# The edge network's loop written out: 32 batches in a row, with constants in every wait

## The chip, the core and the metric

One Trainium2 chip, one of its cores. The metric is the device time of one launch in microseconds. The engines are TensorE (PE; its weight loads are listed apart as PEld), VectorE (DVE), ScalarE (ACT), GpSimd (POOL) and SyncE (SP). Each runs its own list of instructions; they meet only by semaphores.

## What is computed

Four graph layers over 512 nodes with 512 features and 8192 edges. The change touches the last layer's edge network:

```
edge_feat = concatenate([x[src], x[dst], edge_attr])
h = mish(edge_feat @ W1 + b1)                  # 8192 x 512
messages = mish(h @ W2 + b2)                   # 8192 x 512
agg = segment_sum(messages, dst)               # 512 x 512
```

with mish(x) = x * tanh(softplus(x)).

## The kernel before

`edge_mlp` splits the first product by its inputs: x @ W1 is computed once for the nodes as two tables (xa_dram with the bias, xb_dram), and the edge attributes' share lies ready in ec_dram. An edge's row is then the ec row plus two gathered table rows, which GpSimd adds by indirect DMA (L1679 from xa_dram, L1688 from xb_dram) into a buffer g. There are 64 tiles of 128 edges in NB = 32 batches of B = 2 tiles; g has G = 4 buffers. SyncE refills a buffer from ec_dram (L1670) once the batch in it has been used; semaphore `h` tells it.

The batches pass through four stages that overlap: in round k, `mish1` works on batch k + 2, `second` (the W2 product) on batch k + 1, `mish2` on batch k, and `sum` on batch k - 1.

- ScalarE computes tanh(softplus(x)) as sigmoid, arctan and sine. Sigmoid and arctan share a table, sine has another, so each round has two table loads (ACT_TABLE_LOAD): one ahead of the sigmoid of x2 (L1780, stage `mish2`), one ahead of the sine (L1799). Between them lie the copy of hh (L1785), the sigmoid of g (L1791) and the arctans (L1793, L1796); behind them the second sine (L1802).
- VectorE, in order: x2 of tile 0 (L1720), the product that ends mish1 (L1728, which releases `h`), two one-hot matrices (L1732), x2 of tile 1 (L1720), the high and low parts of the transposed `h` (L1740, L1743), the product that ends mish2 (L1750, releases `m`), and its high and low parts (L1752, L1754).
- TensorE: 24 matmuls with W2 (L143, stage `second`; three products for each pair of high and low parts), 8 transposes (L1832), 16 matmuls with the one-hots (L1844, stage `sum`), which add into the same four banks of PSUM in all rounds.

The helper `rounds` (L1637 on) calls one body for each k from -2 to 32. Rounds 2 to 29, in which all stages are on, are a hardware loop on each of the three engines: seven passes of four rounds, written out four times in the loop's body. A semaphore is waited for at a count that grows with k, given as `at(a, c)` = a * k + c; in the loop it depends on the loop's register, so its value is computed by register instructions. The column of dst_f for the one-hots is found in the same way. The first waits of a round on ScalarE are

```
act.wait_ge(sem["x2"], at(B, B))
if k >= 2:
    act.wait_ge(sem["m"], at(1, -1))
act.activation(q2[:, r], x2[:, r], ACT.Sigmoid, scale=-1.0).then_inc(sem["q2"], 1)
```

The table loads are not in the source; the build puts them ahead of the activation that needs them, and it decides which waits hang on which instruction.

Of the kernel before, what the change touches and what calls it, by code (L numbers as in the profile page):

```python
# [1593 lines left out]
def edge_mlp(cx, st):  # L1594
# [8 lines left out]
    B, G = 2, 4  # L1603
    NB = ET // B
# [17 lines left out]
    oh = cx.sb("oh3", [P, 2, B, N], F32R, tmp)  # L1622
# [11 lines left out]

    SPAN = {"mish1": (-2, NB - 3), "second": (-1, NB - 2), "mish2": (0, NB - 1), "sum": (1, NB)}

    def rounds(engine, body):  # L1637

        first, last = 2, NB - 3
        assert (last - first + 1) % G == 0  # L1640

        def plain(k):
            body(k, k % 2, lambda a, c: a * k + c, {s for s, (lo, hi) in SPAN.items() if lo <= k <= hi})

        for k in range(-2, first):
            plain(k)
        with engine.Fori(0, (last - first + 1) // G) as j:
            for k0 in range(first, first + G):
                body(k0, k0 % 2, lambda a, c, k0=k0: j * (G * a) + (a * k0 + c), set(SPAN))
        for k in range(last + 1, NB + 1):  # L1650
            plain(k)

    @block.sync
    def _(sp):
# [37 lines left out]
    @block.vector  # L1692
    def _(dve):
        split.vector(dve, 0, CT)
        for c in range(1, CT, 2):
            dve.tensor_copy(cx.xT[:, c, :], ps[:, c, :]).then_inc(sem["xT"], 1)
        split.vector(dve, CT, CT + 2)
        dve.wait_ge(sem["small"], 32)
        for n in range(NT):
            dve.wait_ge(sem["mm"], n + 1)  # L1700
            dve.tensor_tensor(tables[:, 0, n, :], ps[:, 4 + n, :], b1[:], ALU.add).then_inc(sem["out"], 1)
        split.vector(dve, CT + 2, 2 * CT)
        for n in range(NT):
            dve.wait_ge(sem["mm"], NT + n + 1)
            dve.tensor_copy(tables[:, 1, n, :], ps[:, n, :]).then_inc(sem["out"], 1)
        split.vector(dve, 2 * CT, 3 * CT)
        dve.wait_ge(sem["wh"], 1)
        dve.tensor_tensor(W2l[:], W2f, W2h[:].bitcast(F32), ALU.subtract).then_inc(sem["wl"], 1)
        for c in range(CT):
            dve.wait_ge(sem["mm"], 2 * NT + c + 1)  # L1710
            dve.tensor_copy(cx.xT[:, c, :], ps[:, 4 + c, :]).then_inc(sem["xw"], 1)
        dve.sem_inc(sem["sum"], 2)

        def body(k, r, at, on):

            def second_out(u):
                dve.wait_ge(sem["w2"], at(B, B + u + 1))
                if k >= 1 and u == 0:
                    dve.wait_ge(sem["m"], at(1, 0))
                dve.tensor_tensor(x2[:, 1 - r, u, :], ps[:, 2 + u, :], b2[:], ALU.add).then_inc(sem["x2"], 1)  # L1720

            if "second" in on:
                second_out(0)
            if "mish1" in on:
                dve.wait_ge(sem["t1"], at(1, 3))
                if k >= -1:
                    dve.wait_ge(sem["tr"], at(B, 2 * B))
                dve.tensor_tensor(f[:, 0], g[:, (k + 2) % G], q1[:], ALU.mult).then_inc(sem["h"], 1)  # L1728
            if "mish2" in on:
                dve.wait_ge(sem["sum"], at(1, 1))  # L1730
                for u in range(B):
                    dve.tensor_scalar(oh[:, r, u, :], cx.iota_h[:], cx.dst_f[:, bass.ds(at(B, u), 1)],  # L1732
                                      None, ALU.is_equal).then_inc(sem["oh"], 1)
            if "second" in on:
                second_out(1)
            if "mish1" in on:
                if k >= 0:
                    dve.wait_ge(sem["w2"], at(B, B))
                dve.wait_ge(sem["tr"], at(B, 2 * B + 1))
                dve.tensor_copy(hh[:, r, 0].rearrange("p c e -> p (c e)"), ps[:, 0, :]).then_inc(sem["hh0"], 1)  # L1740
                for u in range(B):
                    dve.wait_ge(sem[f"hh{u}"], at(1, 3))
                    dve.tensor_tensor(hl[:, r, u].rearrange("p c e -> p (c e)"), ps[:, u, :],  # L1743
                                      hh[:, r, u].rearrange("p c e -> p (c e)").bitcast(F32), ALU.subtract
                                      ).then_inc(sem[f"hl{u}"], 1)
            if "mish2" in on:
                dve.wait_ge(sem["t2"], at(1, 1))
                if k >= 1:
                    dve.wait_ge(sem["ml"], at(1, 0))
                dve.tensor_tensor(f[:, 1], x2[:, r], q2[:, r], ALU.mult).then_inc(sem["m"], 1)  # L1750
                dve.wait_ge(sem["m"], at(1, 1))
                dve.tensor_copy(mh[:, r], f[:, 1]).then_inc(sem["mh"], 1)  # L1752
                dve.wait_ge(sem["mh"], at(1, 1))
                dve.tensor_tensor(ml[:, r], f[:, 1], mh[:, r].bitcast(F32), ALU.subtract).then_inc(sem["ml"], 1)  # L1754

        rounds(dve, body)

    @block.scalar
    def _(act):
        act.wait_ge(st["s_xT3"], CT)  # L1760
        act.wait_ge(st["s_w6"], 16)
        split.scalar(act, 0, CT)
        for c in range(0, CT, 2):
            act.wait_ge(split.s_low, 2 * (c + 1))
            act.activation(cx.xT[:, c, :], ps[:, c, :], ACT.Copy).then_inc(sem["xT"], 1)
        act.wait_ge(sem["xT"], CT)
        split.scalar(act, CT, 2 * CT)
        act.wait_ge(st["s_w3x"], 16)
        split.scalar(act, 2 * CT, 3 * CT)
        act.wait_ge(st["s_w7"], 16)  # L1770
        act.activation(W2h[:], W2f, ACT.Copy).then_inc(sem["wh"], 1)

        def body(k, r, at, on):

            own = (k + 2) % G
            if "mish2" in on:
# [4 lines that stand above are left out]
            if "second" in on:  # L1781
                act.wait_ge(sem["tr"], at(B, 2 * B))
                if k >= 1:
                    act.wait_ge(sem["w2"], at(B, 0))
                act.activation(hh[:, 1 - r, 1].rearrange("p c e -> p (c e)"), ps[:, 1, :], ACT.Copy  # L1785
                               ).then_inc(sem["hh1"], 1)
            if "mish1" in on:
                act.wait_ge(s_b[own], at(B * 16 // G, 48 - 8 * own))
                if k >= -1:
                    act.wait_ge(sem["h"], at(1, 2))  # L1790
                act.activation(q1[:], g[:, own], ACT.Sigmoid, scale=-1.0).then_inc(sem["q1"], 1)  # L1791
                act.wait_ge(sem["q1"], at(1, 3))
                act.activation(q1[:], q1[:], ACT.Arctan).then_inc(sem["a1"], 1)  # L1793
            if "mish2" in on:
                act.wait_ge(sem["q2"], at(1, 1))
                act.activation(q2[:, r], q2[:, r], ACT.Arctan).then_inc(sem["a2"], 1)  # L1796
            if "mish1" in on:
                act.wait_ge(sem["a1"], at(1, 3))
                act.activation(q1[:], q1[:], ACT.Sin, bias=cx.half_pi[:], scale=-2.0).then_inc(sem["t1"], 1)  # L1799
            if "mish2" in on:  # L1800
                act.wait_ge(sem["a2"], at(1, 1))
                act.activation(q2[:, r], q2[:, r], ACT.Sin, bias=cx.half_pi[:], scale=-2.0).then_inc(sem["t2"], 1)  # L1802

        rounds(act, body)

    @block.tensor
    def _(pe):
# [7 lines left out]
        def body(k, r, at, on):  # L1815
# [18 lines left out]
            if "sum" in on:  # L1834
# [10 lines left out]
                                          start=False, stop=False)  # L1845
                m.then_inc(sem["sum"], 1)

        rounds(pe, body)
        for c in range(CT):
            pe.matmul(ps[:, 4 + c, :], cx.zero_r[:, 0:P], cx.zero_r[:], start=False, stop=True)  # L1850

# [189 lines left out]
```

## Time and profile before

| what | value |
|---|---|
| median of 3 runs | 1141.8 us (1140.42 to 1144.08) |
| the profiled execution's own time | 1137.51 us |
| its span, first to last instruction | 1135.4 us |
| mean granted TensorE clock | 0.934 |
| busy, whole span | PE 961.8, DVE 755.4, ACT 626.6, POOL 436.9 us |
| busy, 742 to 1076 us (the rounds) | PE 317.7, DVE 263.5, ACT 290.1, POOL 192.9 of 334.0 us |

Times in the trace count from the first instruction. A matmul's record is longer than its share of a pipelined row of matmuls: L143 starts every 0.23 us and each is shown with 0.39. A wait is idle time of the engine ahead of an instruction, with what ended it.

### The profile page before, as it was taken

Reading aid. Unit: us, or ns where it says so; the run is one execution under the profiler, and the core shown is the slowest. Engines: PE = TensorE matmul, PEld = TensorE weight load, DVE = VectorE, ACT = ScalarE, POOL = GpSimd, SP = SyncE. Lnnn points to the kernel's source line nnn. Section 1 sums busy time; section 2 is a strip of 40 time slices with the busy share of each in tenths; the row PEclk is TensorE's granted clock in tenths of the full one; section 3 lists DMA queues with packets and bytes.
Section 4 is the critical chain, followed back from the end, with each engine's and each line's share of the span. In section 5 each row is a group of like instructions: output and inputs, shape, how many; then the busy total and the mean of one; then the engine's idle time right before and its main releaser. Section 6 shows DMA issues by size and latency. Waiting matters only on the chain. (4 is left out here: it accounts for less than half of the span.)

```text
span 1135.4 us, 12960 instructions
## 1 busy us (share of the span) xinstructions
PE 961.8 (85%) x4365; PEld 744.8 (66%) x4365; DVE 755.4 (67%) x1471; ACT 626.6 (55%) x818; POOL 436.9 (38%) x360
## 2 busy tenths in 40 slices
PE   2968878799779788898887989789999999999963
PEld 2745366555457667777766767567877877787742
DVE  7575964565366578448856555568788788787756
ACT  2473365211035346543743443589888888888651
POOL 5774777777300000000000000775766766662010
PEclk8998988799899997999998998899999999999987
DMA  6167246866410060010022305899987887783011
GB/s 221 41 254 298 72 143 234 318 196 190 118 69 1 8 252 1 2 37 1 1 72 88 100 1 204 156 170 207 171 157 130 158 160 132 149 166 55 1 28 38
DMA packets 60848, 136.29 MB, mean 120 GB/s; under 512 B 17280, under 2 KB 17280, under 8 KB 58112
## 3 DMA queue, kind: packets, MB, share of 16 engines
q0 software_dynamic: 28320, 52.54, 25.2%
q1 hardware_dynamic: 29840, 77.89, 19.4%
q10 hardware_dynamic: 2640, 5.24, 1.3%
q8 instruction: 27, 0.44, 0.2%
q14 instruction: 21, 0.17, 0.1%
HBM read 105.60 MB, written 30.05 MB: 119 GB/s over the span
## 5 line engine op out<-in xcount | busy, mean ns | idle before, releaser
L1679 POOL DMA_INDIRECT wB<-xa_dram,src_i x64 | 114.0, 1781 | 493.6 <-DMA xa_dram<-xab 412.4
L193 PE MATMUL ps<-parts 128*128 128x512 f32 x792 | 189.0, 399 | 24.2 <-DVE parts L180 22.5
L193 PEld LDWEIGHTS ps<-parts 128*128 128x128 f32 x792 | 151.1, 193 | 62.5 <-DVE parts L180 16.8
L1844 PE MATMUL ps<-oh,m_hl 128*128 128x512 f32 x512 | 124.8, 396 | 1.1 <-DVE m_hl L1754 1.1
L1688 POOL DMA_INDIRECT wB<-xb_dram,dst_i x64 | 104.9, 1638 | 22.8 <-issue 19.2
L1844 PEld LDWEIGHTS ps<-oh,m_hl 128*128 128x128 f32 x512 | 93.9, 188 | 20.6 <-DVE m_hl L1754 2.0
L143 PE MATMUL ps<-W2h,hh 128*128 128x512 f32 x256 | 101.4, 396 | 3.1 <-DVE hl L1743 3.1
L143 PE MATMUL ps<-W2l,hh 128*128 128x512 f32 x256 | 101.0, 394 | 0.0
L143 PE MATMUL ps<-W2h,hl 128*128 128x512 f32 x256 | 100.7, 393 | 0.0
L861 PE MATMUL ps<-xT,local_f 128*128 128x512 f32 x140 | 78.3, 650 | 6.2 <-DVE xT L697 5.7
L612 POOL DMA_INDIRECT s<-s_dram,pair_i x70 | 70.6, 1008 | 32.1 <-issue 21.0
L617 POOL DMA_INDIRECT wA<-v_dram,dst_s x70 | 73.5, 1050 | 23.4 <-issue 16.1
L312 POOL DMA_INDIRECT row_dram<-rows_in,row_i x64 | 65.5, 1024 | 27.2 <-issue 19.2
L697 DVE TENSOR_TENSOR xT<-wA,p 128x512 f32<-128x512 f32 x70 | 48.2, 693 | 36.5 <-DMA wA<-v_dram,dst_s 20.6
L1743 DVE TENSOR_TENSOR hl<-ps,hh 128x512 fp32r<-128x512 f32 x64 | 44.3, 692 | 28.8 <-ACT hh L1785 27.6
L1720 DVE TENSOR_TENSOR wB<-ps,b_b 128x512 f32<-128x512 f32 x64 | 43.8, 685 | 21.5 <-PE ps L143 21.5
L143 PEld LDWEIGHTS ps<-W2h,hh 128*128 128x128 f32 x256 | 48.8, 190 | 14.1 <-DVE hl L1743 2.8
L143 PEld LDWEIGHTS ps<-W2h,hl 128*128 128x128 f32 x256 | 48.9, 191 | 10.4
L143 PEld LDWEIGHTS ps<-W2l,hh 128*128 128x128 f32 x256 | 48.9, 191 | 10.1
L1780 ACT ACT_TABLE_LOAD x32 | 41.1, 1283 | 26.0 <-DVE wB L1720 25.7
L1728 DVE TENSOR_TENSOR wA<-wB,q 128x1024 f32<-128x1024 f32 x32 | 39.4, 1232 | 23.1 <-ACT q L1799 22.9
L1832 PE MATMUL ps<-ident,wA 128*128 128x128 f32 x256 | 35.0, 281 | 18.1 <-DVE wA L1728 18.1
(354 smaller groups left out, 2060.3 us busy)
## 6 DMA issues: line engine op xcount, KB each, us to landing
ec_dram<-ec SPq DMA_DIRECT2D x16, 1024.0 KB, 4.5
wB<-ec_dram SPq DMA_DIRECT2D x32, 512.0 KB, 6.5
s_dram<-wB SPq DMA_DIRECT2D x4, 2048.0 KB, 7.5
wB<-in_L_gnn_W_dram SPq DMA_DIRECT2D x4, 2048.0 KB, 12.2
wA<-in_L_gnn_W_dram SPq DMA_DIRECT2D x2, 2048.0 KB, 9.4
wB<-in_L_gnn_W_dram SPq DMA_DIRECT2D x1, 4096.0 KB, 14.9
wA<-in_L_gnn_W_dram SPq DMA_DIRECT2D x3, 1024.0 KB, 13.2
wA<-in_L_gnn_Wfc_dram SPq DMA_DIRECT2D x1, 2048.0 KB, 20.7
```

Of the source, the lines that this page charges most:

```text
L143: m = pe.matmul(out, lhsT, rhs, start=(k == 0), stop=(k == len(pairs) - 1))
L193: m = pe.matmul(self.ps[:, bank + n, :], a[:, i % 2, 0, cols], b[:, i % 2, 1, :], start=first and j == 0, stop=last and j == 2)
L312: pool.indirect_dma_start(st["row_dram"], Offset(ap=row_i[:, t:t + 1], axis=0), rows_in[:, t, :], None).then_inc(st["s_scatter"], 16)
L612: pool.indirect_dma_start(s[:, t, :], None, st["s_dram"], Offset(ap=pair_i[:, t:t + 1], axis=0)).then_inc(s_sg[g], 16)
L617: pool.indirect_dma_start(vg[:, t % V, :], None, st["v_dram"], Offset(ap=dst_s[:, t:t + 1], axis=0)).then_inc(s_vg[t % V], 16)
L697: dve.tensor_tensor(pv[:, t % R, :].rearrange("p (h d) -> p h d", h=H0), vg[:, t % V, :].rearrange("p (h d) -> p h d", h=H0), p[:, t, :].u ...
L861: pe.matmul(out, one_hot, pv[:, t % R, :], start=False, stop=False)
L1679: pool.indirect_dma_start(g[:, k % G, u, :], None, st["xa_dram"], Offset(ap=cx.src_i[:, B * k + u:B * k + u + 1], axis=0), compute_op=ALU. ...
L1688: pool.indirect_dma_start(g[:, b % G, u, :], None, st["xb_dram"], Offset(ap=cx.dst_i[:, B * b + u:B * b + u + 1], axis=0), compute_op=ALU. ...
L1720: dve.tensor_tensor(x2[:, 1 - r, u, :], ps[:, 2 + u, :], b2[:], ALU.add).then_inc(sem["x2"], 1)
L1743: dve.tensor_tensor(hl[:, r, u].rearrange("p c e -> p (c e)"), ps[:, u, :], hh[:, r, u].rearrange("p c e -> p (c e)").bitcast(F32), ALU.su ...
L1844: m = pe.matmul(ps[:, 4 + c, :], a[:, 1 - r, u, c * P:(c + 1) * P], oh[:, 1 - r, u, :], start=False, stop=False)
```

## The change

`rounds` loses its loop and its argument `engine`; all 35 rounds are written out, with a constant in each wait and in the column of dst_f. The bodies stay as they are.

```diff
-    def rounds(engine, body):
-
-        first, last = 2, NB - 3
-        assert (last - first + 1) % G == 0
-
-        def plain(k):
+    def rounds(body):
+
+        for k in range(-2, NB + 1):
             body(k, k % 2, lambda a, c: a * k + c, {s for s, (lo, hi) in SPAN.items() if lo <= k <= hi})
-
-        for k in range(-2, first):
-            plain(k)
-        with engine.Fori(0, (last - first + 1) // G) as j:
-            for k0 in range(first, first + G):
-                body(k0, k0 % 2, lambda a, c, k0=k0: j * (G * a) + (a * k0 + c), set(SPAN))
-        for k in range(last + 1, NB + 1):
-            plain(k)
...
                 for u in range(B):
-                    dve.tensor_scalar(oh[:, r, u, :], cx.iota_h[:], cx.dst_f[:, bass.ds(at(B, u), 1)],
+                    dve.tensor_scalar(oh[:, r, u, :], cx.iota_h[:], cx.dst_f[:, B * k + u:B * k + u + 1],
...
-        rounds(dve, body)
+        rounds(body)
```

and the same call on ScalarE and TensorE. Eleven lines fall away, so L1780 of before is L1769 after, and so on.

The order of instructions on ScalarE, before, at the loop's first round. Semaphore numbers are used again by later phases and are printed with the name of their first user: so_skip is `x2`, so_tile is `m`, so_total is `tr`, so_tile_of is `w2`. ISA and REGISTER_ALU are register instructions, which can carry a wait.

```order
L1647 ISA
L1779 ISA [waits so_skip]
L1780 ACT_TABLE_LOAD
L1780 ACTIVATE q2<-wB 128x1024 [waits so_tile]
L1782 REGISTER_ALU
L1784 REGISTER_ALU [waits so_total]
L1785 ACTIVATE hh<-ps 128x512 [waits so_tile_of]
```

The second round of the body is like it (L1779 REGISTER_ALU waits for so_skip). The third, and the fourth alike, still before:

```order
L1780 ACT_TABLE_LOAD [waits so_tile]
L1780 ACTIVATE q2<-wB 128x1024 [waits so_skip]
L1782 REGISTER_ALU
L1785 ACTIVATE hh<-ps 128x512 [waits so_tile_of,so_total]
L1791 ACTIVATE q1<-wB 128x1024 [waits so_rank,s0_iota]
```

The same place on ScalarE after the change, in round 2 and in every later one up to 29:

```order
L1769 ACT_TABLE_LOAD [waits so_tile]
L1769 ACTIVATE q2<-wB 128x1024 [waits so_skip]
L1774 ACTIVATE hh<-ps 128x512 [waits so_tile_of,so_total]
L1780 ACTIVATE q1<-wB 128x1024 [waits so_rank,s0_gb]
L1782 ACTIVATE q1<-q1 128x1024 [waits so_iota]
```

The wait for `x2` has moved from ahead of the table load to behind it in the first two of every four rounds.

VectorE before, the first round of the loop's body from x2 of tile 0 to x2 of tile 1 (so_count is `t1`, so_pack is `sum`):

```order
L1719 ISA [waits so_tile_of]
L1720 TENSOR_TENSOR wB<-ps,b23_b 128x512 [waits so_tile]
L1725 REGISTER_ALU
L1727 REGISTER_ALU [waits so_count]
L1728 TENSOR_TENSOR wA<-wB,q1 128x1024 [waits so_total]
L1730 REGISTER_ALU
L1732 ISA [waits so_pack]
L1732 TENSOR_SCALAR oh3<-iota_h,dst_f 128x512
L1732 ISA
```

and after:

```order
L1709 TENSOR_TENSOR wB<-ps,b23_b 128x512 [waits so_tile,so_tile_of]
L1717 TENSOR_TENSOR wA<-wB,q1 128x1024 [waits so_total,so_count]
L1721 TENSOR_SCALAR oh3<-iota_h,dst_f 128x512 [waits so_pack]
L1721 TENSOR_SCALAR oh3<-iota_h,dst_f 128x512
L1709 TENSOR_TENSOR wB<-ps,b23_b 128x512 [waits so_tile_of]
```

The register instructions are gone and their waits hang on the instructions that compute; the order of these is unchanged.

## Rows read from the trace of the kernel before

**Rows 1.** The waits from 784 to 1040 us: total, times, longest, in us.

```profile
ACT L1780 <- DVE wB L1720: 22.0, 12, 1.9
...
PE ps L1832 <- DVE wA L1728: 11.0, 13, 1.0
...
ACT q L1780 <- DVE wB L1720: 6.3, 13, 0.6
```

**Rows 2.** Stretches: length, busy of PE, PEld, DVE, ACT, POOL, clock, DMA share, GB/s.

```profile
826.09:868.14 42.05, 40.35 (x192) 33.19 (x192) 33.46 (x45) 37.05 (x37) 26.30 (x16) 1.00 0.78 144
...
804.52:815.31 10.79, 10.12 (x49) 8.19 (x47) 7.90 (x11) 9.26 (x9) 7.95 (x6) 1.00 0.92 170
815.31:826.46 11.15, 10.21 (x49) 8.27 (x49) 8.27 (x12) 9.62 (x10) 7.86 (x5) 1.00 0.82 148
```

**Rows 3.** Timeline of ScalarE: start, length, what, idle before and its releaser.

```profile
785.89 1.06 ACT L1780 ACTIVATE q<-wB 128x1024 f32<-128x1024 f32 x1 [0.43 <-DVE wB L1720]
...
793.96 1.28 ACT L1780 ACT_TABLE_LOAD   x1
795.78 1.06 ACT L1780 ACTIVATE q<-wB 128x1024 f32<-128x1024 f32 x1 [0.54 <-DVE wB L1720]
...
797.22 1.05 ACT L1791 ACTIVATE q<-wB 128x1024 f32<-128x1024 f32 x1
...
801.62 1.15 ACT L1799 ACTIVATE q<-q,half_pi 128x1024 f32<-128x1024 f32 x1
...
805.62 1.28 ACT L1780 ACT_TABLE_LOAD   x1 [1.80 <-DVE wB L1720]
806.91 1.06 ACT L1780 ACTIVATE q<-wB 128x1024 f32<-128x1024 f32 x1
```

**Rows 4.** Timeline of VectorE, the same round.

```profile
801.99 0.69 DVE L1720 TENSOR_TENSOR wB<-ps,b_b 128x512 f32<-128x512 f32 x1 [0.82 <-PE ps L143]
802.90 1.22 DVE L1728 TENSOR_TENSOR wA<-wB,q 128x1024 f32<-128x1024 f32 x1 [0.21 <-ACT q L1799]
...
804.83 0.68 DVE L1720 TENSOR_TENSOR wB<-ps,b_b 128x512 f32<-128x512 f32 x1
```

**Rows 5.** Timeline of TensorE: transposes of rounds 2, 5, 28, 29, and round 5's L143.

```profile
773.30 1.09 PE L1832 MATMUL ps<-ident,wA 128*128 128x128 f32 x8
...
799.07 0.39 PE L143 MATMUL ps<-W2h,hh 128*128 128x512 f32 x1
...
804.28 0.40 PE L143 MATMUL ps<-W2h,hl 128*128 128x512 f32 x1
804.52 1.03 PE L1832 MATMUL ps<-ident,wA 128*128 128x128 f32 x8
...
1046.59 1.03 PE L1832 MATMUL ps<-ident,wA 128*128 128x128 f32 x8
...
1056.56 1.03 PE L1832 MATMUL ps<-ident,wA 128*128 128x128 f32 x8
```

**Rows 6.** Line L1732: the register instructions on VectorE's queue, ns min/median/max.

```profile
L1732 DVEq FUSED_REGOPS  x56: 46/50/71, 772.1 to 1055.0; - x56
```

**Rows 7.** The page: instructions, TensorE's instruction queue, one group of straight code.

```profile
PE 961.8 (85%) x4365; PEld 744.8 (66%) x4365; DVE 755.4 (67%) x1471; ACT 626.6 (55%) x818; POOL 436.9 (38%) x360
...
q8 instruction: 27, 0.44, 0.2%
...
L193 PE MATMUL ps<-parts 128*128 128x512 f32 x792 | 189.0, 399 | 24.2 <-DVE parts L180 22.5
```

**Rows 8.** A refilled buffer of g: TensorE's wait, GpSimd's gathers, landing from 800 to 1040.

```profile
857.25 1.09 PE L1832 MATMUL ps<-ident,wA 128*128 128x128 f32 x8 [0.66 <-DVE wA L1728]
...
864.52 2.36 POOL L1679 DMA_INDIRECT wB<-xa_dram,src_i  x1 [5.01 <-DMA wB<-ec_dram]
...
871.06 1.54 POOL L1688 DMA_INDIRECT wB<-xb_dram,dst_i  x1 [0.30 <-issue]
...
DMA to landing us min/median/max: 5.2/6.4/7.6
```

More of the change, by code:

```diff
@@ L1802, in body @@
                 act.activation(q2[:, r], q2[:, r], ACT.Sin, bias=cx.half_pi[:], scale=-2.0).then_inc(sem["t2"], 1)
-        rounds(act, body)
+        rounds(body)
     @block.tensor
@@ L1846, in body @@
                 m.then_inc(sem["sum"], 1)
-        rounds(pe, body)
+        rounds(body)
         for c in range(CT):
```

## The prediction, made before the changed kernel was run

> **What bounds the kernel now.** I read the waits of the edge network's loop first, then the stretches of one pass and of single rounds, then the timelines of ScalarE, VectorE and TensorE over one round of each kind.
>
> The waits [rows 1] give two sorts at the first activation of a round, sigmoid(x2) at L1780. Twelve times its table load waits for L1720, up to 1.9 us, 22.0 us in all. Thirteen times the table load does not wait and the activation behind it does, for 0.6 us at most. TensorE waits 13 times for `h` (L1728), 11.0 us in all. The DMA is in neither row.
>
> One pass of the loop (four rounds) takes 42.05 us, and TensorE is busy for 40.35 of them [rows 2]. The passes are alike: three others that I asked for took 42.02 to 42.08, two 41.92. Within a pass the TensorE rounds differ: 10.79 and 11.15 in the rows shown, against 9.96 from transpose to transpose (804.52 less 794.56; the later pair in [rows 5], 1056.56 less 1046.59, gives 9.97). So TensorE is the limit in two rounds of a pass and somebody else in the other two.
>
> Who that is stands in ScalarE's timeline [rows 3]. In the round of 795.78 the load of the sigmoid table ran at 793.96, while ScalarE had nothing else, and x2 was waited for afterwards: the sigmoid comes 9.89 us after the previous one (785.89). In the round after it the load starts only at 805.62, after 1.80 us of waiting for x2, and the sigmoid at 806.91: 11.13 us after its predecessor. The load, 1.28 us, has fallen into a ring: x2 ready, sigmoid, ..., Sin L1799 (801.62, ends 802.77), `h` L1728 (802.90), one-hots, x2's second half (L1720, 804.83), next sigmoid [rows 3, 4]. Without the load the ring takes 9.8 to 9.9, just under TensorE's 9.97; with it 11.13, well over.
>
> **The change, part by part.** (1) The order of ScalarE's instructions, shown above, is the part that counts. Before, the first two rounds of each pass put the wait on x2 into a register instruction ahead of the table load; the last two hang it on the activation behind the load. After, every round is of the second sort, since a constant fits in the activation's own wait; the load then waits only for `m` of two rounds earlier, long done. Fourteen late loads (two in each of seven passes) become early.
>
> What does a round then take? ScalarE's ring offers 9.89 at most. TensorE's offers 9.97. I checked that no ring through both is longer, with TensorE's L143 of a round starting at 0. In [rows 4, 5] L143 starts at 799.07, the first half of x2 (L1720) at 801.99, so 2.92; `h` can follow at 3.53 and takes 1.23, ending at 4.76; TensorE reaches the transposes at 804.52, so 5.45. The last L143 ends at 5.61 (804.28 + 0.40), x2's second half ends 0.68 later, and the sigmoid starts at about 6.33. From sigmoid to the end of Sin L1799 is 6.99 (795.78 to 801.62, and 1.15), so 13.32; the next round's `h` may start from 9.97 + 3.53 = 13.50 by VectorE's order and must by 9.97 + 4.22 = 14.19. ScalarE is thus 0.87 us ahead of what would stall TensorE, and TensorE sets the pace: 9.97.
>
> The sum goes by TensorE's own transposes. Round 2 starts them at 773.30, with no wait ahead; round 29 at 1056.56 [rows 5]: 283.26 us for 27 rounds. 27 x 9.97 = 269.19. The difference is **14.1 us**. Round 2 itself gains nothing, as TensorE was not waiting there. What follows round 29 is the same straight code before and after, and TensorE enters it in the same state, two quick rounds after the last stall.
>
> (2) Register work removed. The computed offset of the one-hots costs two operations of 50 ns a round on VectorE's queue [rows 6], the same class as the sums for the waits; the loop's branch comes seven times. In the last two rounds of a pass most of these are present and TensorE still does 9.96 and 9.97 there [rows 5], so I cost them at nothing: cover is VectorE's idle time (33.46 busy of 42.05 [rows 2]). If it were uncovered, 28 x 0.1 = 2.8 us more would be gained; that is my lower end.
>
> (3) Instructions added. TensorE gets 24 more rounds of 48 matmuls and 48 weight loads, 2304 instructions. Its fetches are the 27 packets of queue 8 [rows 7] for about 2 x 4365 - 2304 = 6426 distinct instructions, 238 each, so 9 to 10 packets more. Whether a fetch stalls it: the 792 matmuls of L193 are straight code, and of their 24.2 us of idle time 22.5 are VectorE's [rows 7]. That leaves 1.7 us over some 7 packets (1584 / 238), 0.25 each at most, hence 0 to 2.4 us for the change. I take 0, because the straight rounds at either end show no gap. The Trainium skill, in "Runtime: NRT & Kernel Launch", section "Instruction fetch mechanics", says that sequential fetch is prefetched and a block boundary mostly hidden, while a taken branch out of the fetched window stalls; by that the added code is free as well, and if the loop's branch had stalled there would be more to gain; the trace shows no gap at a pass's end to recover.
>
> Another rule of the skill bears on the load's price. "ScalarE: Activation LUTs", section "What ACT_TABLE_LOAD costs", gives 1283 ns and about as much again of drain for each switch. The row agrees on the load (1.28) and not on the drain: 805.62 + 1.28 = 806.90, and the sigmoid starts at 806.91 [rows 3]. By the page a late load would cost 2.66 and its removal would still stop at TensorE's 9.97, so the sum would not move.
>
> (4) The gathers must keep up with shorter rounds. A buffer of g is released by `h`, refilled by SyncE from ec_dram, then gathered into twice by GpSimd. Because the second gather of a batch is issued behind the first of the next, the path runs from `h` of one round to the sigmoid of g (L1791) three rounds on. In a bad case: `h` ends as TensorE's wait does at 857.25, the first gather starts at 864.52 (7.3 later), the last at 871.06 (6.5), landing 7.6 at most [rows 8]: 21.4. Allowed after the change: 3 x 9.97 = 29.91, less the way from L1791 to the end of `h` in one round (797.22 in [rows 3] to 804.12 in [rows 4], 6.9), so 23.0. It fits with 1.6 to spare. Only early, where the 2 MB of weights crowd the queues, is it tight: round 5 would read g at 773.30 + 2 x 9.97 - 5.45 + 6.33 + 1.44 = 795.56 instead of 797.22, 1.66 earlier. If its gather landed only just then and did not move, 1.66 - 0.87 = 0.8 us are lost, once. Its release comes 1.3 earlier too, so I take 0.
>
> Sum: 14.1, with ends at 14.1 - 2.4 - 0.8 = 10.9 and 14.1 + 2.8 = 16.9. Against the profiled execution's 1137.5 that is 1123.4. The median of the runs, 1141.8, lies 4.3 above the profiled one (the runs from 2.9 to 6.6 above), and I carry this over: **1127.7 us**. By the bounds and that spread, its own range is 1124 to 1131.
>
> **Rivals.** *Another pacing.* Some wait through VectorE that the alternation now hides takes over, and rounds settle between 9.97 and today's mean of 10.49. For it: three engines lie within 0.2 us of one another. Against: rounds 5 and 29 run at 9.96 and 9.97, and each is the second quick one in a row; only longer runs of them are untested. At 10.2 the gain is 27 x 0.29 = 7.8, so 1134.0. Chance 0.15.
>
> *Only the register work counts,* because the tables' load lies beside something else anyway: then 0 to 2.8 us, 1139 to 1141.8. Against it are the 11.13 and the 9.89, which differ by 1.24, the load's length. Chance 0.05.
>
> *TensorE's fetch stalls,* the case on the slower side. While the gathers hold the DMA queues (share 0.78 to 0.92 in [rows 2]), a packet of instructions comes late at each of 9 to 10 boundaries. It decides from 14.1 / 9.7 = 1.45 us a packet; at 3 us it is 29 lost less 14, 1157. L193's 0.25 speaks against it, but that code ran in other stages, with other DMA loads. Chance 0.05.
>
> *The gathers become the ring.* Round = (path + 6.9) / 3, over 10.49 once the path is 24.6, that is 3.2 above the bad case; at 26 it is 10.97, 13 us slower, 1155. The loop's gathers vary by 2.4 in landing. Chance 0.03.
>
> **How the numbers follow.** The forecast holds 0.72. Under 0.3% (3.4 us) this kernel's runs tell nothing. Slower: 0.05 + 0.03 = 0.08. Same: 0.05 and 0.01 of the pacing's tail. Faster: the rest, 0.86. The range reaches over the forecast's own and most of the pacing: 1124 to 1135.
>
> **What would show it.** On ScalarE, L1780's table load never waits more than a few tenths, and the sigmoids come 9.97 apart throughout; TensorE's waits for L1728 at L1832 vanish between rounds 3 and 29; seven stretches of four rounds take 39.9 instead of 42.0. Queue 8 shows 36 or 37 packets. I am wrong if TensorE's rounds stay above 10.1, if L1791 waits for the gathers beyond the first rounds, or if TensorE shows gaps with no releaser.

## The result, and the profile after

| | median | runs |
|---|---|---|
| before | 1142.4 us | 6, 1140.42 to 1144.08 |
| written out | 1130.1 us | 6, 1127.85 to 1135.04 |
| ratio | 0.9893 | 95% interval 0.9879 to 0.9908 |

The forecast was 1127.7 us in 1124 to 1135, a gain of 14.1 us; measured are 12.3. The profiled execution is the slowest of the six (1135.04, span 1133.0), while the one of before was faster than all six of its runs (1137.51). A difference of the two spans would be misleading; rounds are compared.

ScalarE first, in rounds 5 and 6, the two that [rows 3] shows before:

```profile
798.05 1.28 ACT L1769 ACT_TABLE_LOAD   x1
799.67 1.06 ACT L1769 ACTIVATE q<-wB 128x1024 f32<-128x1024 f32 x1 [0.34 <-DVE wB L1709]
...
811.81 1.28 ACT L1769 ACT_TABLE_LOAD   x1
813.44 1.06 ACT L1769 ACTIVATE q<-wB 128x1024 f32<-128x1024 f32 x1 [0.34 <-DVE wB L1709]
```

No late table load is left: the load waits for nothing and the sigmoid behind it waits for x2. Of the 32 loads at this line none waits; in the kernel before 14 of 32 do. The waits from 823.7 to 1050 us (total, times, longest) answer to [rows 1]:

```profile
POOL wB L1668 <- DMA wB<-ec_dram: 45.2, 16, 4.4
DVE wB L1709 <- PE ps L143: 24.8, 22, 1.1
ACT q L1769 <- DVE wB L1709: 15.5, 23, 1.9
```

The row of TensorE waiting for `h`, 11.0 us in [rows 1], is gone from there on; VectorE now waits for TensorE. Its transposes (L1832 before) of rounds 7, 8, 28 and 29:

```profile
833.69 1.03 PE L1821 MATMUL ps<-ident,wA 128*128 128x128 f32 x8
843.65 1.04 PE L1821 MATMUL ps<-ident,wA 128*128 128x128 f32 x8
...
1042.98 1.04 PE L1821 MATMUL ps<-ident,wA 128*128 128x128 f32 x8
1052.95 1.03 PE L1821 MATMUL ps<-ident,wA 128*128 128x128 f32 x8
```

From round 7 to 29 that is 219.26 us for 22 rounds, 9.97 each, with no wait ahead of any of them. Four rounds, which had 42.05 us with TensorE busy for 40.35 [rows 2], now read:

```profile
833.69:873.55 39.86, 39.86 (x193) 33.35 (x192) 33.58 (x45) 37.05 (x37) 27.82 (x17) 1.00 0.84 158
```

Busy and length are equal: TensorE has no gap left. What this execution lost lies ahead of that. Each line runs from the transposes of one round to those of the next, from round 2 to round 6:

```profile
778.07:788.62 10.55, 10.12 (x50) 8.20 (x48) 7.79 (x11) 8.35 (x9) 3.04 (x2) 1.00 0.97 240
788.62:798.66 10.04, 10.04 (x49) 8.40 (x50) 8.70 (x13) 9.62 (x10) 6.80 (x4) 1.00 0.67 121
798.66:812.07 13.41, 10.13 (x50) 8.20 (x48) 8.02 (x11) 9.01 (x10) 11.28 (x8) 1.00 0.95 168
812.07:823.72 11.65, 11.65 (x49) 9.59 (x50) 8.90 (x13) 10.28 (x10) 8.18 (x6) 0.85 0.88 158
```

They sum to 45.65 us where four undisturbed ones take 39.9: 5.8 lost. Most of it begins in ScalarE's and GpSimd's timelines (first L1780, the sigmoid of g, in round 5, then the first gather of batch 8, whose buffer was refilled behind the weight loads):

```profile
805.19 1.06 ACT L1780 ACTIVATE q<-wB 128x1024 f32<-128x1024 f32 x1 [3.98 <-DMA wB<-xb_dram,dst_i]
```

```profile
790.94 1.54 POOL L1668 DMA_INDIRECT wB<-xa_dram,src_i  x1 [9.53 <-DMA wB<-ec_dram]
```

SyncE issued that refill at 777.39 and GpSimd could start on it at 790.94, 13.5 us later. Round 5 reads batch 7, whose second gather GpSimd issues behind this first gather of batch 8, and so it was held up too. The sigmoid waited 3.98 us, TensorE 3.28, and in the next round its granted clock read 0.85, with 0.50 (the lower of its two levels, 1.2 GHz) from 813 to 816 us; that round is 1.7 us longer than 9.97. In round 3 the sigmoid had already waited 1.20 us for its gathers, and the line that ends at it has 10.55.

### The profile page after: what moved, and what is told of

Same layout as the page of the kernel before. It is cut to its first block and busy times, and to the rows that moved or that the text cites. A ratio compares the mean times of both kernels' runs of the same rounds, so it can differ in the third digit from the quotient of the medians.

```text
span 1133.0 us, 12677 instructions
## 1 busy us (share of the span) xinstructions
PE 968.7 (85%) x4365; PEld 752.4 (66%) x4365; DVE 756.1 (67%) x1471; ACT 627.4 (55%) x818; POOL 439.7 (39%) x360
## 5 line engine op out<-in xcount | busy, mean ns | idle before, releaser
L143 PE MATMUL ps<-W2h,hh 128*128 128x512 f32 x256 | 101.7, 397 | 2.6 <-DVE hl L1732 2.6
L143 PE MATMUL ps<-W2l,hh 128*128 128x512 f32 x256 | 101.3, 396 | 0.0
L143 PE MATMUL ps<-W2h,hl 128*128 128x512 f32 x256 | 101.0, 394 | 0.0
L617 POOL DMA_INDIRECT wA<-v_dram,dst_s x70 | 73.4, 1048 | 23.1 <-issue 15.5
L312 POOL DMA_INDIRECT row_dram<-rows_in,row_i x64 | 67.8, 1060 | 27.4 <-issue 19.2
L143 PEld LDWEIGHTS ps<-W2h,hh 128*128 128x128 f32 x256 | 49.0, 191 | 14.0 <-DVE hl L1732 2.5
L143 PEld LDWEIGHTS ps<-W2h,hl 128*128 128x128 f32 x256 | 49.1, 192 | 10.4
L143 PEld LDWEIGHTS ps<-W2l,hh 128*128 128x128 f32 x256 | 49.1, 192 | 10.2
L862 PEld LDWEIGHTS ps<-p,local_f 128*128 128x128 f32 x140 | 27.4, 196 | 35.1 <-issue 35.1
L1732 DVE TENSOR_TENSOR hl<-ps,hh 128x512 fp32r<-128x512 f32 x64 | 44.3, 692 | 9.6 <-ACT hh L1774 8.3
L758 ACT ACTIVATE local_f<-local 128x512 f32<-128x512 bf16 (+1 forms) x18 | 11.0, 616 | 66.6 <-PE ps L862 66.6
L1769 ACT ACTIVATE q<-wB 128x1024 f32<-128x1024 f32 x32 | 34.0, 1062 | 24.0 <-DVE wB L1709 24.0
```

The source lines that it names most:

```text
L143: m = pe.matmul(out, lhsT, rhs, start=(k == 0), stop=(k == len(pairs) - 1))
L312: pool.indirect_dma_start(st["row_dram"], Offset(ap=row_i[:, t:t + 1], axis=0), rows_in[:, t, :], None).then_inc(st["s_scatter"], 16)
L617: pool.indirect_dma_start(vg[:, t % V, :], None, st["v_dram"], Offset(ap=dst_s[:, t:t + 1], axis=0)).then_inc(s_vg[t % V], 16)
```

## The experiments

All ran on one core and were compared with the kernel before on the same chip; ratios are to it. Loop_swap, act_flat, act_loop and flat_wlast ran on one chip, after_again, flat_late, flat_w2x and act_flat_wlast on a second, before_again and loop_wlast on a third; the kernel before had 1142.3, 1142.6 and 1141.4 us there. What was expected is quoted as written ahead of each run.

**The loop kept, only the table loads moved** (loop_swap). In the loop's body k is 2 to 5, so `k == 2` means the first round of every pass.

```diff
+                if k == 2:
+                    act.wait_ge(sem["m"], at(1, -1))
                 act.wait_ge(sem["x2"], at(B, B))
-                if k >= 2:
+                if k > 3:
                     act.wait_ge(sem["m"], at(1, -1))
```

> The hardware loop stays on all three engines with its register work; only ScalarE's first waits change in the first two of every four rounds, so that the table load stands ahead of the wait for x2 (round 2 waits for m first, round 3 leaves the wait for m out, which x2 implies as VectorE releases both in order). Theory (the place of the table load is all of it): as fast as the written-out kernel, 1128 to 1131 us, TensorE rounds at 9.97 us from round 7 on. Rival (the register work and the branches are what the change saved): 1140 to 1142 us.

Measured: 1131.0 us, ratio 0.9896 (0.9863 to 0.9929), next to 0.9893 for the written-out kernel; executions from 1125.1 to 1137.1. Its rounds 7 to 29 take 9.96 to 9.98. ScalarE's timeline in a first round of a pass (round 10), where the loop's kernel had the late load, and TensorE's stretch from round 7 to round 29:

```profile
850.24 1.28 ACT L1782 ACT_TABLE_LOAD   x1
852.15 1.06 ACT L1782 ACTIVATE q<-wB 128x1024 f32<-128x1024 f32 x1 [0.63 <-DVE wB L1720]
```

```profile
831.29:1050.56 219.27, 219.27 (x1058) 183.46 (x1057) 184.58 (x243) 204.00 (x199) 135.97 (x80) 1.00 0.76 142
```

None of its 32 loads waits, and these 22 rounds take 219.27 us where the written-out kernel takes 219.26. All register instructions on VectorE and TensorE and all branches are still there, and the gain is whole. It is the table load's place. In round 5 TensorE waited 3.06 us for `h` here too.

**Only ScalarE written out** (act_flat), with `rounds` as before for VectorE and TensorE. `flat` is the changed kernel's `rounds` under another name:

```diff
-        rounds(act, body)
+        flat(body)
```

> Only ScalarE's rounds are written out; VectorE and TensorE keep the loop. Theory: all of the gain, 1128 to 1131 us. Rival (register work on VectorE and TensorE counts): the gain is shared out, 1134 to 1142 us.

Measured: 1126.8 us, ratio 0.9857 (0.9832 to 0.9881), somewhat better than expected. In its profile round 2's transposes start at 777.71 and round 29's at 1046.80, 269.09 us for 27 rounds; the forecast had 269.19. TensorE had no wait in rounds 3 to 6 of this execution.

**The complement** (act_loop), VectorE and TensorE written out and ScalarE in the loop.

```diff
-                    dve.tensor_scalar(oh[:, r, u, :], cx.iota_h[:], cx.dst_f[:, bass.ds(at(B, u), 1)],
+                    dve.tensor_scalar(oh[:, r, u, :], cx.iota_h[:], cx.dst_f[:, B * k + u:B * k + u + 1],
...
-        rounds(dve, body)
+        flat(body)
...
-        rounds(pe, body)
+        flat(body)
```

> The complement: VectorE and TensorE written out, ScalarE keeps the loop with its late table loads. Theory: no gain, 1141 to 1143 us, four rounds still 42 us. Rival: most of the gain, 1130 to 1136 us.

Measured: 1139.3 us, ratio 0.9972 (0.9956 to 0.9988). The slow rounds are still there, but the kernel is 3.2 us faster, a little beyond "no gain". TensorE's transposes of rounds 17 to 19 here:

```profile
932.70 1.03 PE L1837 MATMUL ps<-ident,wA 128*128 128x128 f32 x8
943.30 1.09 PE L1837 MATMUL ps<-ident,wA 128*128 128x128 f32 x8 [0.47 <-DVE wA L1733]
954.34 1.09 PE L1837 MATMUL ps<-ident,wA 128*128 128x128 f32 x8 [0.85 <-DVE wA L1733]
```

They are 10.60 and 11.04 apart, where the kernel before has 10.79 and 11.15 [rows 2] (up to 11.25 in other passes). VectorE shows a part of the reason. The sine that the product waits for, the product that releases `h`, and the one-hots behind it, in this kernel:

```profile
951.87 1.15 ACT L1804 ACTIVATE q<-q,half_pi 128x1024 f32<-128x1024 f32 x1
953.06 1.23 DVE L1733 TENSOR_TENSOR wA<-wB,q 128x1024 f32<-128x1024 f32 x1 [1.04 <-ACT q L1804]
954.20 0.87 DVE L1737 TENSOR_SCALAR oh<-iota_h,dst_f 128x512 fp32r<-128x512 f16 x2
```

and in the same place of the kernel before:

```profile
950.04 1.15 ACT L1799 ACTIVATE q<-q,half_pi 128x1024 f32<-128x1024 f32 x1
951.31 1.24 DVE L1728 TENSOR_TENSOR wA<-wB,q 128x1024 f32<-128x1024 f32 x1 [1.14 <-ACT q L1799]
952.47 0.97 DVE L1732 TENSOR_SCALAR oh<-iota_h,dst_f 128x512 fp32r<-128x512 f16 x2
```

From the start of the sine to the start of the product it is 1.19 us here and 1.27 in the kernel before. That holds in every round from 800 to 1050 us where the product waits for the sine: 1.18 or 1.19 in act_loop and in flat_late (below), 1.27 or 1.28 in all three profiles of the looped kernel. So VectorE's register work costs 0.09 us on ScalarE's ring in a slow round. The pair of one-hots, 0.10 us shorter in these lines, is not shown to come from it: among 24 rounds of the kernel before, with the same register instructions in each, 15 have 0.87 or 0.88 us and 9 have 0.97, and the written-out kernel, which computes no offset, has 0.97 in 10 of 24, while act_loop and flat_late never have it. What makes the pair longer is open.

A steady pass here is 10.60 + 11.04 + 10.03 + 9.96 = 41.63 us and not 42.05, which would be 2.9 us over seven; 2 x 0.09 of the 0.42 are the product's start. From round 2 to round 29 the profile has 281.60 us against 283.26, only 1.7 less, as in round 5 the sigmoid of g waited 0.88 us for its gathers: from round 4 to 6 it took 10.34 and 11.04 us, where later passes have 9.96 and 10.60. Once the load is early TensorE is the limit, and the same register work is free (`loop_swap`). The two effects don't add up.

**Written out, but with the table loads late** (flat_late). ScalarE waits for m first, then for x2, in every round from 2 on. These are 30 rounds and not 28, as rounds 30 and 31 have this stage too.

```diff
-                act.wait_ge(sem["x2"], at(B, B))
                 if k >= 2:
                     act.wait_ge(sem["m"], at(1, -1))
+                act.wait_ge(sem["x2"], at(B, B))
```

> All rounds written out, but ScalarE waits for m first and for x2 second, which puts the wait for x2 ahead of the table load in all 28 rounds. Theory: the ring with the load in it is 11.04 us in act_loop's rounds, so 27 x (11.04 - 9.97) = 29 us more than the written-out kernel, 1155 to 1159 us, slower than the looped kernel although it has no loop. Rival (writing out is what helps): 1128 to 1135 us.

Measured: 1160.8 us, ratio 1.0149 (1.0116 to 1.0182): slower than the loop, and above the 1159 expected. ScalarE's timeline:

```profile
804.03 1.28 ACT L1769 ACT_TABLE_LOAD   x1 [1.69 <-DVE wB L1709]
805.32 1.06 ACT L1769 ACTIVATE q<-wB 128x1024 f32<-128x1024 f32 x1
...
815.05 1.28 ACT L1769 ACT_TABLE_LOAD   x1 [1.69 <-DVE wB L1709]
```

11.02 us a round, as act_loop's slow rounds had said. From round 2 to round 29 the profile has 297.59 us, 28.5 more than the 269.10 of after_again (below); the medians differ by 32.5. Of the rest 2.3 us lie behind round 29's transposes (81.9 us to the end, against 79.6), where rounds 30 and 31 have the late load as well; what is left is within the spread of single executions, 7 or 8 us for either kernel. So it isn't the writing out that brings the gain: on this chip two waits in the other order turn the change from 14 us faster to 18 slower.

**The weight loads last** (flat_wlast). On the written-out kernel:

```diff
-            if b == 2 * G:
-                sp.dma_start(W[:, 0:CT, :], ...)
-                sp.dma_start(W[:, CT:2 * CT, :], ...)
             sp.wait_ge(sem["h"], b - G + 1)
             sp.dma_start(g[:, b % G], ...)
+        sp.dma_start(W[:, 0:CT, :], ...)
+        sp.dma_start(W[:, CT:2 * CT, :], ...)
```

> The written-out kernel with the two 1 MB loads of W3 and W4 issued after the last refill of g and not ahead of the fifth. In the profiled execution of the written-out kernel round 5 waited 4.0 us for its gather and TensorE's clock then fell for some 6 us, 5.7 us in all over rounds 3 to 6. Theory (these loads hold up the refill): the waits go and 2 to 5 us are gained, 1125 to 1128 us. Rival (the gathers are late for another cause): 1129 to 1131 us.

Measured: 1126.8 us, ratio 0.9865 (0.9841 to 0.9890). The gather whose refill had stood behind the weights (9.53 us of waiting above) waits no longer than its neighbours, and starts 6.5 us after its refill's issue at 775.15 and not 13.5:

```profile
781.60 1.94 POOL L1667 DMA_INDIRECT wB<-xa_dram,src_i  x1 [2.83 <-DMA wB<-ec_dram]
```

and rounds 3 to 6 take 9.96 or 9.97 each.

**The written-out kernel again** (after_again), unchanged, to see whether that wait is always there.

> The written-out kernel unchanged, on the same chip as the others of this call. What is open: its first profile had a 4.0 us wait for the gathers in round 5 and act_flat's had none. Theory (that wait comes and goes from one execution to the next, with the landing of the refill behind the weight loads): median 1127 to 1131 us with a spread of some 5 us between executions. Rival (act_flat's mix of loops is itself the faster kernel): after_again stays at 1130 or above, every execution with the wait.

Measured: 1128.3 us, ratio 0.9883 (0.9849 to 0.9916), executions from 1126.4 to 1134.1. This profile has no wait in rounds 3 to 6: its refill was issued at 777.29 and the gather behind it began at 788.21, 10.9 us later and not 13.5. The transposes of rounds 2 and 29:

```profile
777.97 1.03 PE L1821 MATMUL ps<-ident,wA 128*128 128x128 f32 x8
...
1047.07 1.03 PE L1821 MATMUL ps<-ident,wA 128*128 128x128 f32 x8
```

269.10 us for 27 rounds. The wait comes and goes, as the theory said. In this comparison the change is worth 14.3 us (1142.6 less 1128.3), in the first 12.3.

**The suspected crowd doubled** (flat_w2x): 2 MB more of loads behind the weights, into a tile that nothing reads. SyncE waits for them at the end of its list, which the cut leaves out.

```diff
                 sp.dma_start(W[:, CT:2 * CT, :], ...)
+                for i in range(2):
+                    sp.dma_start(spare[:, i], rows(io["L3_gnn_W4"])).then_inc(sem["spare"], 16)
```

> The written-out kernel with 2 MB of loads more behind the two 1 MB weight loads, into memory that nothing reads. Theory (they delay the refill of g and so round 5): the refill lands some 8 us later still, at some 4 MB by 240 GB/s = 17 us after its issue and more, and the wait in round 5 grows from 0 to 4 us to 6 to 12 us: 1134 to 1142 us. Rival (the wait has another cause): 1128 to 1131 us.

Measured: 1137.5 us, ratio 0.9957 (0.9937 to 0.9977), 9 us above after_again on the same chip. The profiled execution, the fastest of twelve, has the refill issued at 779.13 and

```profile
794.59 1.65 POOL L1672 DMA_INDIRECT wB<-xa_dram,src_i  x1 [11.83 <-DMA wB<-ec_dram]
```

15.5 us later, and the sigmoid of g in round 5 waits 4.34 us, TensorE 3.56. The time is as expected, the wait of 6 to 12 us is not there: it is hardly longer than the 3.98 and 3.28 of the first profile, whose refill took 13.5 us, and the rounds from 2 to 29 lose 3.8 us in all (272.91 against 269.10). So the longer landing is shown, and that the kernel is slower; that the 9 us are lost in round 5's wait is not, as no slower execution was profiled.

**Only ScalarE written out, with the weights last** (act_flat_wlast), the edits of act_flat and flat_wlast together.

> Only ScalarE written out, and the weight loads issued last. Theory: both act on different waits and the register work is off the path once TensorE is the limit, so it equals flat_wlast, 1126 to 1128 us. Rival (VectorE's and TensorE's register work counts): 1 to 3 us slower than flat_wlast.

Measured: 1126.3 us, ratio 0.9861 (0.9831 to 0.9890), the same as flat_wlast within the intervals. VectorE's and TensorE's loops show no cost, and in its profile rounds 2 to 29 take 269.10 us, as with both written out.

**The kernel before again, and with the weights last** (before_again, loop_wlast).

> The looped kernel unchanged, for a second profile. What is open: from the transposes of round -2 to those of round 2 its profile took 40.4 us, and four profiles of kernels without late table loads took 42.7 to 43.1, with a wait of 2.2 to 2.9 us for the gathers of batch 1. Theory (that wait hangs on how the first gathers land, and not on the loop): the looped kernel can show it too, 40.4 to 43 us. Rival (the written-out rounds bring it): 40.4 us again. Time 1141 to 1144 us, rounds of 10.8 and 11.2 us in two of every four.

Measured: 1142.3 us, ratio 1.0006 (0.9985 to 1.0027). This time ScalarE waited for the gathers of batch 1:

```profile
741.13 1.06 ACT L1791 ACTIVATE q<-wB 128x1024 f32<-128x1024 f32 x1 [2.52 <-DMA wB<-xb_dram,dst_i]
```

and rounds -2 to 2 took 43.1 us (734.73 to 777.82), 2.7 more than in the profile shown ahead of the prediction. So this wait is not the change's; the first profile of before had happened to miss it, which is part of why it lay below the median.

> The looped kernel with the two weight loads issued last. Theory: its rounds 3 to 5 had no wait for gathers, as the late table loads left that much room, so nothing is gained: 1140 to 1143 us. Rival (the loads cost the looped kernel as much as the other): 1138 us or less.

The edit is that of flat_wlast, on the looped kernel. Measured: 1141.9 us, ratio 1.0007 (0.9989 to 1.0025): nothing, as expected. With the weights in their old place the looped kernel's gather started 11.8 us after the refill's issue in the first profile (773.27 to 785.07) and 9.5 in the second, but round 5's sigmoid of g comes 1.6 us later than in the written-out kernel, counted from round 2's transposes (23.9 us against 22.3), and waited in neither.

## Why the prediction was right, and where it was off

- *The late table load is what two rounds in four pay for.* Right, shown from both sides: with the load early in the loop the gain is whole (loop_swap 0.9896), with it late in straight code there is a loss (flat_late 1.0149). One detail was left out: round 2's late load cost 0.2 us ahead of the transposes from which the sum counts (11.15 us from round 1 to round 2 before, 10.97 after).
- *TensorE sets the pace afterwards, at 9.97 us.* Right: 9.97 over 22 rounds, and 269.09 to 269.11 us for the 27 rounds in four undisturbed profiles (act_flat, after_again and the two with the weights last), where 269.19 was forecast. No ring through ScalarE and VectorE showed.
- *The register work costs nothing.* Right in its sum, but not in its reason. VectorE's idle time does not cover all of it in the slow rounds: 0.09 us a round lie on the ring, 1.3 us over fourteen of them (act_loop, faster by 3.2 us in all). It is free after the change because the limit has moved. The 2.8 us that I kept as the lower end is not to be had on top.
- *Added instructions cost nothing.* Right: queue 8 carries 36 packets and not 27, and TensorE has no gap in rounds 7 to 29.
- *The gathers have room: 0 in the sum, 0.8 us at most in round 5.* This term was mis-sized, and two of the prediction's own signs missed by it in the first profile: TensorE waited for `h` in rounds 3 and 5, and the first of the seven stretches took 45.65 us. I took the refill to land as it did in the one profile of before. It took 9.5 to 13.5 us from issue to the first gather in eight profiles with the weights in their old place, and at 13.5 round 5 waited 4.0 us, with another 1.7 us by the clock and 0.6 in round 3: 5.8 lost and not 0.8. That the weight loads hold up the refill is shown by moving them (6.1 to 6.5 us in three profiles) and by loading twice as much (15.5). Of the four profiles with early table loads and the weights in their old place two had round 5's wait (after and loop_swap, at 13.5 and 12.3 us) and two had none (after_again and act_flat, at 10.9 and 9.5). Why the landing differs so much from one execution to the next is open.
- *Carrying 4.3 us over from the profiled execution to the median.* Right in size, with no cause given when it was made. The second profile of the kernel before is 5.0 us longer than the first: 2.7 by the wait for batch 1, 1.8 ahead of the rounds, where nothing was changed.

The sum was 14.1; 12.3 are measured in the first comparison and 14.3 in the second. The 1.8 us missing from the first are of the size of the gathers' term, averaged over executions that have the wait and that don't, but that this is where they went is not shown.

The ratios of the versions with the weights last (0.9865, 0.9861) lie within the intervals of the written-out kernel's second run. Their 11 executions average 1126.7 us and end at 1128.6, the 12 of the written-out kernel average 1129.9 and end at 1135.0; but act_flat, with the weights in their old place, averages 1126.5 over five. The gathers' wait doesn't explain the scatter by itself: the kernel before, with no such wait in its two profiles, spreads from 1136.4 to 1146.6 us in one set, and in the twelve profiles the first transposes of the rounds come anywhere from 731.1 to 739.1 us.

## What to carry to other kernels

Look at what stands between a wait and the instruction it was written for. A table load that could run while an engine waits is worth its whole length when the wait is put behind it, and a loop's computed waits, or just the order of two waits in the source, can push it in front. A gather that is ready can stand in its queue behind one that is not, as batch 7's did. When a ring is shortened until another engine is the limit, price every side effect against the new limit; and give a transfer's landing the spread of several executions, since one profile shows one draw.

## What the runs showed of the hardware that was not expected

After TensorE's 3.28 us of idling in round 5 its granted clock read 0.95 from 812.07 to 813 us, 0.50 (1.2 GHz) from there to 816, 0.84 up to 817, and then 1.00 (2.4 GHz) again. In loop_swap an idle time of 3.06 us at the same place, and in flat_w2x one of 3.56 us, were followed by rounds of 10.04 and 10.05 us at a clock of 1.00, so without it. Where VectorE has register instructions ahead of its product, one of which carries the wait for the sine (L1727), the product starts 1.27 us after the sine's start and not 1.18, although the engine was idle before it: that work isn't hidden behind the wait.
